# Experts' weighted sums on two column halves of the array, an output product over 128 rows, and output weights spread by ScalarE

**Profiler page.** The page is one execution under the profiler, slowest core; times in us unless marked ns, Lnnn a source line. Parts: engine busy times, 40 slices in busy tenths (PEclk is TensorE's granted clock), DMA queues, the critical chain, the costliest instruction groups (busy, mean ns, idle before and its releaser), DMA issues.

```text
span 1450.9 us, 25040 instructions
## 1 busy us (share of the span) xinstructions
PE 1301.9 (90%) x8203; PEld 951.2 (66%) x8203; DVE 1135.1 (78%) x1395; ACT 889.6 (61%) x2158; POOL 22.5 (2%) x20
## 2 busy tenths in 40 slices
PE   2665689999999999999999999999999999999894
PEld 1221257667776787668767777667776776788674
DVE  3499988989989998899978998799889987643220
ACT  2534327775777667765776567766786675656451
POOL 0000000000000000000000000000000000000000
PEclk9978769999999999999999999999999999999895
DMA  3321472456755585456545585555545674365302
GB/s 84 101 97 63 130 145 84 103 138 152 149 124 131 110 179 126 113 118 150 125 95 131 124 179 119 122 139 125 145 90 127 155 152 99 76 114 106 67 19 46
DMA packets 242729, 168.64 MB, mean 116 GB/s; under 512 B 175280, under 2 KB 212384, under 8 KB 242592
## 3 DMA queue, kind: packets, MB, share of 16 engines
q1 hardware_dynamic: 242592, 166.92, 49.6%
HBM read 120.21 MB, written 46.68 MB: 115 GB/s over the span
## 4 chain that ended last, share of the span: by engine, by line
PE 73%; issue 13%; DVE 6%; ACT 4%; DMA 3%; SPq 1%; POOL 0%; DVEq 0%; ACTq 0%; POOLq 0%
PE O L745 13%; PE Y L636 12%; PE S L721 9%; PE Q L710 8%; PE PT L731 7%; PE X L677 7%; PE X L687 5%; PE X L696 4%; DMA mixed_rows<-V 2%; PE X L669 2%; PE X L615 1%; PE X L660 1%; DVE nmax L1210 1%; ACT Pm L920 1%; DVE bx L1094 1%
## 5 line engine op out<-in xcount | busy, mean ns | idle before, releaser
L920 ACT ACTIVATE Pm<-S,nmax 128x256 f32<-128x256 f32 x512 | 238.0, 474 | 218.8 <-DVE nmax L1210 218.3
L1087 DVE TENSOR_TENSOR_SCAN bx<-dA,bx 128x1024 f32<-128x1024 f32 x128 | 293.3, 2292 | 13.5 <-DVE bx L1083 0.5
L1210 DVE TENSOR_REDUCE nmax<-S 128x2 f32<-128x512 f32 x256 | 170.9, 682 | 161.7 <-PE S L721 155.0
L636 PE MATMUL Y<-bx,cst 128*128 128x512 f32 x512 | 259.9, 637 | 27.7 <-DVE bx L1094 27.7
L745 PEld LDWEIGHTS O<-v,PTs 128*128 128x128 f32 x2048 | 255.2, 193 | 27.6 <-issue 23.4
L745 PE MATMUL O<-v,PTs 128*128 128x64 f32 x2048 | 263.5, 272 | 0.0
L636 PEld LDWEIGHTS Y<-bx,cst 128*128 128x128 f32 x512 | 94.8, 200 | 137.0 <-issue 94.5
L859 ACT ACTIVATE dA<-dt,a_neg 128x510 f32<-128x510 f32 x256 | 168.9, 717 | 23.5 <-DVE bx L1087 20.2
L731 PE MATMUL PT<-cst,Pm 128*128 128x128 f32 x1024 | 161.4, 280 | 19.1 <-ACT PTs L927 13.7
L731 PEld LDWEIGHTS PT<-cst,Pm 128*128 128x128 f32 x1024 | 116.4, 143 | 92.1 <-issue 85.8
L927 ACT ACTIVATE PTs<-PT 128x512 f32<-128x512 f32 x256 | 154.2, 602 | 19.8 <-PE PT L731 19.4
(11 more groups left out here) (125 smaller groups left out, 1325.8 us busy)
## 6 DMA issues: line engine op xcount, KB each, us to landing
Bb<-bc_rows SPq DMA_DIRECT2D x64, 512.0 KB, 4.8
Cb<-bc_rows SPq DMA_DIRECT2D x64, 512.0 KB, 5.9
mixed_rows<-V SPq DMA_DIRECT2D x64, 256.0 KB, 5.4
v<-mixed_rows SPq DMA_DIRECT2D x64, 256.0 KB, 5.5
attn_rows<-attn SPq DMA_DIRECT2D x64, 256.0 KB, 2.5
A2b<-attn_rows SPq DMA_DIRECT2D x64, 256.0 KB, 6.0
proj_rows<-V SPq DMA_DIRECT2D x32, 256.0 KB, 2.1
P<-proj_rows SPq DMA_DIRECT2D x32, 256.0 KB, 7.5
```

What stands on the lines that cost most here:

```text
L636: last = nc.tensor.matmul(Y[m][:, :], ident, bx[:, c % 3, j, :], start=False, stop=(c >= NCH - 2 and j == 1))
L920: last = nc.scalar.activation(Pm[:, i % 2, it, :], S[i % 2][:, it * L:(it + 1) * L], ACT.Exp, bias=nmax[:, i % 2, it:it + 1], accum_out=ls ...
L1087: nc.vector.tensor_tensor_scan(flat, dA[:, c % 2].rearrange("p j s t -> p (j s t)"), flat, 0.0, ALU.mult, ALU.add).then_inc(s_scan.sem, 1)
L1210: nc.vector.tensor_reduce(nmax[:, i % 2, :], S[i % 2][:, :].rearrange("p (i j) -> p i j", i=2), AX.X, ALU.max, negate=True).then_inc(s_mx. ...
```

**Timings so far.**

- time, median of 3: 1448.66 us (1447.98 to 1448.8)
- the profiled execution: 1452.65 us, span 1450.9 us
- mean granted TensorE clock: 0.955
- PE busy (x matmul passes): 1301.9 us, 90% (x8203)
- PE weight loads: 951.2 us, 66%
- DVE busy: 1135.1 us, 78%
- ACT busy: 889.6 us, 61%
- z matmuls, L687: x1024, 76.6 us, mean 231 ns
- zT copy, L908: x64, 67.7 us, mean 1058 ns

**Computes.**

```python
q = einsum('btc,hdc->bhtd', x, Wq);  k = einsum('btc,hdc->bhtd', x, Wk)
v = einsum('bthe,bted->bhtd', mix_v, einsum('btc,edc->bted', x, Wv))
attn = einsum('bhij,bhjd->bihd', softmax(q * scale @ k), v)
mask_o = one_hot(top_k(einsum('btc,hec->bthe', x, Wd), 2)).sum(axis=3)
res = einsum('bthe,bthd,efd->bthf', mask_o, attn, Wo)
return res.sum(axis=2)
```

**Patch.** The 8 experts are split into two groups of 4. A `z` product, one per group of rows, becomes two products with the same stationary operand `A2b` and 32 columns of `bdo` each; their results go to PSUM partitions 0 to 63 and 64 to 127. `zT` is 128 x 32 x 32 in place of 64 x 64 x 32, the copy from PSUM takes 128 x 256 elements in place of 64 x 512, `wo_t` holds two experts over its 128 rows, and `out` makes 4 products per block of 128 tokens with a contraction over 128 rows, in place of 8 over 64. The setup loads `Wo` in two transfers and turns it in one step in place of two. `spread` for the output goes from one VectorE instruction of 2048 elements per partition to eight ScalarE activations of 256, each with one column of `mask_o` as the scale; the transposition that writes `moT` now also waits for the spread of the sequence before. Most slots of the plan are laid down anew.

```diff
-        wo_t = sb("wo_t", [DH, NE, DM])
+        wo_t = sb("wo_t", [P, NE // 2, DM])
-        zT = sb("zT", [DH, 64, 32])
+        zT = sb("zT", [P, 32, 32])
...
-                        last = nc.tensor.matmul(X[0:DH, r * DH:(r + 1) * DH], A2b[:, 8 * j + r, :],
-                                                bdo[:, 8 * j + r, :, :].rearrange("p k e -> p (k e)"), start=True, stop=True)
+                        for half in range(2):
+                            last = nc.tensor.matmul(X[half * DH:(half + 1) * DH, r * 32:(r + 1) * 32], A2b[:, 8 * j + r, :],
+                                                    bdo[:, 8 * j + r, :, 4 * half:4 * half + 4], start=True, stop=True)
...
-                        for e in range(NE):
+                        for e in range(NE // 2):
                             last = nc.tensor.matmul(X[:, bb * P:(bb + 1) * P],
                                                     zT[:, 8 * e + 4 * bb:8 * e + 4 * bb + 4, :].rearrange("p g r -> p (g r)"),
-                                                    wo_t[:, e, :], start=(e == 0), stop=(e == NE - 1))
+                                                    wo_t[:, e, :], start=(e == 0), stop=(e == NE // 2 - 1))
...
-                    nc.scalar.activation(zT.rearrange("p (e g) r -> p r g e", e=NE)[:, 8 * j:8 * j + 8],
-                                         X[0:DH, :].rearrange("p (r g e) -> p r g e", r=8, e=NE), ACT.Copy).then_inc(s_zs.sem, 1)
-
+                    nc.scalar.activation(zT.rearrange("p (e g) r -> p r g e", e=NE // 2)[:, 8 * j:8 * j + 8],
+                                         X[:, 0:256].rearrange("p (r g e) -> p r g e", r=8, e=NE // 2), ACT.Copy).then_inc(s_zs.sem, 1)
+                elif name == "spread" and stage != "A0":
+                    s = a[0]
+
+                    act.wait_ge(s_z.sem, s_z.at(k, 4 * s))
...
+                    act.wait_ge(s_moT.sem, s_moT.at(k, s + 1))
+                    for d in range(8):
+                        last = nc.scalar.activation(bdo[:, :, d, :], moT[:, :, :], ACT.Copy, scale=mask_o[:, d:d + 1])
+                    last.then_inc(s_bdo.sem, 1)
...
+                    dve.wait_ge(s_bdo.sem, s_bdo.at(k, s))
                     nc.vector.transpose(moT[:, :, :].rearrange("p r e -> p e r"), mo[:, :, :]).then_inc(s_moT.sem, 1)
...
-                elif name == "spread":
-                    s = a[0]
-
-                    dve.wait_ge(s_z.sem, s_z.at(k, 4 * s))
...
-                    dve.wait_ge(s_moT.sem, s_moT.at(k, s + 1))
-                    nc.vector.tensor_tensor(bdo[:, :, :, :], grow(moT[:, :, :], 2, 8), grow(grow(mask_o, 1, 32), 3, NE),
-                                            ALU.mult).then_inc(s_bdo.sem, 1)
```

The plan, a few of its lines (slots of all engines, then of those that differ):

```diff
         plan(6.5, ("A2a", "spread", 0))
-        plan(7.0, ("A2a", "z", 0, 0), scalar=7.5)
-        plan(8.0, ("A2a", "z", 0, 1))
...
+        plan(7.5, ("A2a", "z", 0, 0))
+        plan(9.0, ("A2a", "z", 0, 1), scalar=9.5)
...
-        plan(18.0, ("M0", "norm"), sync=0.0, gpsimd=10.5)
-        plan(19.5, ("M0", "scale"))
-        plan(20.0, ("M0", "transpose"))
...
+        plan(0.0, ("M0", "norm"), gpsimd=3.0)
+        plan(14.0, ("M0", "scale"))
+        plan(16.5, ("M0", "transpose"))
```

More of the change, by code:

```diff
@@ L177, in build @@
         ws_stage, wd_stage = vst[:, 512:640], vst[:, 640:768]
-        wo_stage = vst[:, 768:1280].rearrange("p (e d) -> p e d", e=NE)
+        wo_stage = vst[:, 768:1280].rearrange("p (e x d) -> p e x d", e=NE // 2, x=2)
         wmod_stage = vst[:, 1280:2048]
@@ L185, in build @@
         SETUP_DVE = 18
-        N_STATE, N_HEADS = 12, 6
+        N_STATE, N_HEADS = 12, 7
         def bank(name):
@@ L250, in plan @@
                     PLAN[e].append((at.get(e, time), step))
-        plan(0.5, ("M2", "gate"), sync=0.0)
+        plan(0.5, ("M2", "gate"), sync=1.0)
         plan(0.5, ("M1", "start"))
[L254 to L257, removed]
+        plan(0.5, ("M2", "project"))
+        plan(2.0, ("M2", "residual"), sync=14.0, gpsimd=6.0)
+        plan(3.0, ("M2", "scale"))
@@ L258, in build @@
+        plan(3.5, ("M2", "transpose"))
         plan(0.0, ("A2a", "attn", 0))
-        plan(0.0, ("A2a", "store", 0, 3))
+        plan(2.0, ("A2a", "store", 0, 3))
         plan(2.0, ("A2a", "read", 0))
         plan(6.5, ("A2a", "spread", 0))
-        plan(7.0, ("A2a", "z", 0, 0), scalar=7.5)
-        plan(8.0, ("A2a", "z", 0, 1))
[L264 to L271, removed]
-        plan(8.5, ("A0", "rank", 4))
[L273 to L278, removed]
+        plan(7.5, ("A2a", "z", 0, 0))
+        plan(9.0, ("A2a", "z", 0, 1), scalar=9.5)
@@ new lines, in build @@
+        plan(10.0, ("A2a", "z", 0, 2), scalar=10.5)
+        plan(11.0, ("A2a", "z", 0, 3), scalar=10.5)
+        plan(11.5, ("A2a", "out", 0), sync=20.5)
+        plan(4.0, ("A0", "gates", 0))
+        plan(4.5, ("A0", "gates", 1))
+        plan(6.0, ("A0", "rank", 1))
+        plan(8.5, ("A0", "rank", 2))
+        plan(8.5, ("A0", "rank", 3))
+        plan(8.5, ("A0", "rank", 4))
+        plan(8.5, ("A0", "rank", 5))
+        plan(8.5, ("A0", "rank", 6))
+        plan(9.5, ("A0", "rank", 7))
@@ L279, in build @@
+        plan(9.5, ("A0", "top2"), scalar=8.5)
+        plan(5.5, ("A0", "values", 0))
+        plan(2.0, ("A0", "keep", 0))
         plan(6.5, ("A0", "values", 1))
         plan(3.0, ("A0", "keep", 1))
-        plan(8.5, ("A0", "values", 2))
+        plan(8.0, ("A0", "values", 2))
         plan(3.0, ("A0", "keep", 2))
[L283 to L287, removed]
@@ L288, in build @@
-        plan(12.5, ("A0", "mix", 0))
-        plan(9.0, ("A0", "put", 0))
-        plan(12.5, ("A0", "spread", 1))
[L291 to L295, removed]
+        plan(8.5, ("A0", "values", 3))
+        plan(3.5, ("A0", "keep", 3))
+        plan(10.0, ("A0", "turn"))
+        plan(4.5, ("A0", "refetch"))
+        plan(11.0, ("A0", "spread", 0))
@@ L296, in build @@
+        plan(12.0, ("A0", "mix", 0), scalar=11.5)
+        plan(5.5, ("A0", "put", 0))
+        plan(12.5, ("A0", "spread", 1))
+        plan(13.0, ("A0", "mix", 1), scalar=12.5)
+        plan(6.0, ("A0", "put", 1))
+        plan(14.0, ("A0", "spread", 2))
+        plan(13.5, ("A0", "mix", 2))
+        plan(6.5, ("A0", "put", 2))
         plan(14.5, ("A0", "spread", 3))
         plan(14.0, ("A0", "mix", 3), scalar=14.5)
-        plan(10.5, ("A0", "put", 3))
+        plan(8.5, ("A0", "put", 3))
@@ L299, in build @@
         plan(14.5, ("A0", "spread", 4))
         plan(14.5, ("A0", "mix", 4), scalar=15.0)
-        plan(13.0, ("A0", "put", 4))
-        plan(15.0, ("A0", "spread", 5))
+        plan(19.5, ("A0", "put", 4))
+        plan(15.5, ("A0", "spread", 5))
         plan(16.0, ("A0", "mix", 5), scalar=16.5)
[L304 to L308, removed]
@@ L309, in build @@
-        plan(19.0, ("A0", "mix", 7), scalar=19.5)
-        plan(24.0, ("A0", "put", 7))
-        plan(11.5, ("A0", "fetch", 0))
-        plan(28.0, ("A0", "fetch", 1))
-        plan(18.0, ("M0", "norm"), sync=0.0, gpsimd=10.5)
-        plan(19.5, ("M0", "scale"))
-        plan(20.0, ("M0", "transpose"))
-        plan(19.0, ("A2b", "attn", 1), sync=25.5)
-        plan(25.5, ("A2c", "store", 0, 0))
-        plan(31.5, ("A2c", "store", 0, 1))
-        plan(31.5, ("A2c", "store", 0, 2))
-        plan(2.5, ("A2b", "store", 1, 0))
@@ L321, in build @@
[L321 to L327, removed]
-        plan(22.5, ("A2b", "z", 1, 1), scalar=23.5)
[L329 to L339, removed]
-        plan(31.5, ("M0", "log"))
[L341 to L365, removed]
+        plan(12.0, ("A0", "put", 5))
+        plan(16.0, ("A0", "spread", 6))
+        plan(17.5, ("A0", "mix", 6), scalar=18.0)
@@ new lines, in build @@
+        plan(16.5, ("A0", "put", 6))
+        plan(16.5, ("A0", "spread", 7))
+        plan(19.0, ("A0", "mix", 7), scalar=19.5)
+        plan(22.5, ("A0", "put", 7))
+        plan(9.5, ("A0", "fetch", 0))
+        plan(26.0, ("A0", "fetch", 1))
+        plan(0.0, ("M0", "norm"), gpsimd=3.0)
+        plan(14.0, ("M0", "scale"))
+        plan(16.5, ("M0", "transpose"))
+        plan(17.0, ("A2b", "attn", 1), sync=28.0)
+        plan(22.0, ("A2c", "store", 0, 0))
+        plan(31.5, ("A2c", "store", 0, 1))
@@ new lines, in build @@
+        plan(28.5, ("A2c", "store", 0, 2))
+        plan(2.0, ("A2b", "store", 1, 0))
+        plan(7.0, ("A2b", "store", 1, 1))
+        plan(9.0, ("A2b", "store", 1, 2))
+        plan(11.0, ("A2b", "store", 1, 3))
+        plan(18.5, ("A2b", "read", 1))
+        plan(20.5, ("A2b", "spread", 1))
+        plan(21.0, ("A2b", "z", 1, 0), scalar=21.5)
+        plan(17.0, ("M0", "project", 0))
+        plan(22.5, ("A2b", "z", 1, 1), scalar=23.5)
+        plan(22.0, ("M0", "project", 1))
+        plan(25.5, ("A2b", "z", 1, 2), scalar=26.5)
@@ new lines, in build @@
+        plan(27.0, ("A2b", "z", 1, 3), scalar=27.5)
+        plan(29.0, ("A2b", "out", 1), vector=30.5, sync=31.5)
+        plan(20.5, ("M0", "conv", 0))
+        plan(22.0, ("M0", "silu", 0))
```

(106 more changed lines are left out.)

**After the run.** Change in run time: -2.4%.

The changed kernel takes 1414.56 us (median of 4 runs, 1412.56 to 1418.36) against 1448.73 us, a ratio of 0.976 with a 95% interval of 0.9728 to 0.9791: about 34 us faster. The profiled execution, the slowest of the four, took 1418.36 us, span 1416.6 us, at a mean granted clock of 0.957.

What follows compares the result with a forecast made beforehand. TensorE was taken as the bound: z steps add 45 to 68 us, the output product saves 30, net plus 15 to 38, and some 5 us of waits are added, giving 1478 us, range 1434 to 1500.

Steps and rivals of the forecast that it cites:

- What bounds the kernel: TensorE bounds the kernel where the change acts: busy 485.88 of 500 us, ScalarE 342.04 us.
- The saving in the output product: Output product: 16 passes for 32, 3.76 us to an estimated 1.88 us; 16 sequences give back 30 us.
- The z step: z products on TensorE: 32 passes for 16, 1.07 us to 1.7 to 2.1 us; 64 steps add 45 to 68 us.
- the sum: TensorE's z cost of 45 to 68 us less 30 us saved in the output product: net plus 15 to 38 us.
- the row: Output product's pass, 117 ns with 128 stationary columns, against 67 ns in z: a short pass seems to follow what is loaded.
- The way to the other side: Column halves of the array work side by side: z stays near 1.07 us, about 1422 us; chance of faster 0.24.
- ScalarE's part: Spread on ScalarE: 128 activations at 0.35 us, some 45 us, in blocks of about 3 us; some 5 us of TensorE waits.
- The copy to `zT`: ScalarE's copy of the z results falls from 1.06 us to perhaps 0.6, 29 us over 64.
- The new order of the steps: The plan's new slots are worth little, since only 14 us in 500 are idle.

**Why the prediction was wrong.**

The forecast was 1478 us, slower, with a range from 1434 to 1500 us and a chance of 0.24 for faster. The time was 1414.56 us against 1448.73 us, 2.4% faster (interval 2.1 to 2.7%).

**The main cause.** The output product needs half of its passes, since it contracts over 128 rows instead of 64: 16 passes and 1.79 us per sequence in place of 32 and 3.76 us, which over 16 sequences is 32 us on TensorE, an engine that is busy 97% of the steady stretch. The price that was feared for it, twice as many z products, is not charged: a z step takes 1.06 us for 32 passes where it took 1.07 us for 16. The column halves and the 128-row product alone, with nothing else of the change, gave a ratio of 0.9778, or 32 us. With the output product made twice in the changed kernel, which keeps everything else, 28 us came back (an estimated 23 to 33 by the intervals), while TensorE's idle time stayed at 153.3 us.

**What bounds the kernel.** TensorE was named as the bound, and that held: before and after it is busy 485 or 486 of 500 us, and moving the spread to ScalarE alone, which takes 34 us of work from VectorE, made the kernel slower (ratio 1.0036).

**The saving in the output product.** Forecast at 1.88 us a sequence and 30 us in all; the trace has 1.97 us and 32 us. This step was right.

**The z step: the step that failed.** It was said that each z step would go from 1.07 us to between 1.7 and 2.1 us, because a pass's time follows the columns that are loaded and loads don't run side by side; this put 45 to 68 us on TensorE, and with the 30 us saved a net of plus 15 to 38 us. In place of the 45 to 68 us the runs showed nothing: the step takes 1.06 us. That a pass mostly follows the loaded columns was right, that loads don't run side by side was not. With the loops exchanged, so that eight products in a row used the same column half, a step took 1.77 us, 55 ns a pass, just what was forecast, and the kernel took 1439.78 us. As the change orders them, lower half and upper half in turn, a pass costs 33 ns. The order of the two loops alone is worth 26 us.

**What the sum did with that price.** Even with a z step of 1.77 us the kernel was not slower than the one before: its ratio was 0.9941 (0.9913 to 0.9969). So the sum failed at a second place, in that it passed all of a step's length on to the time. With the loops exchanged the z products took 48.5 us more, but TensorE's idle time fell by 14.2 us and its other products took 10.6 us less, so the profiled execution was 23.7 us longer.

**How the row was misread.** That a short pass follows what is loaded was read from the output product's pass of 117 ns against 67 ns in the z step. But that pass both loads and moves 128 columns where z loads and moves 64, so it can't tell the two apart. A cleaner row was in the same chain of the kernel before, the product of probabilities and values (start and length in us, and 8 passes):

```profile
737.59 0.84 PE O L745 x8
```

Its passes load 128 and move 64 columns and take 105 ns, which bears the reading out. The way to the other side, that the two column halves work side by side, was named, with 1422 us, and then held unlikely on one comparison: a pass of the scores, which use two row halves of the array, takes 132 ns, and that isn't less than the 117 ns of a pass that loads 128 columns. But a scores pass moves 256 columns, and the query product shows what 256 columns cost without halves, 0.92 us for 4 passes or 230 ns. The scores' passes, with as many columns loaded and moved, were thus already 1.7 times as fast. The scores contract over 64 rows and the query product over 128, but that by itself doesn't shorten a pass: the output product's took 117 ns over 64 rows and 112 ns over 128. So that both halves work at once could be read from the profile, though no run here changed the scores. The comparison with 117 ns could not rule out loads side by side either: a scores pass has far more to move than a z pass. The Trainium skill, "TensorE: Matmul & The Clock Gate", in the table under "Why this matters for your kernels", states for products with few output rows that each output should be put at its own range of PSUM partitions, so that it lands in a distinct column group, as with row groups, where the products run concurrently. This trace agrees, 33 ns against 55 ns a pass. "TensorEngine Tiling (Array Packing)", also of the Trainium skill, states under Key Properties that different tiles can load weights and multiply in parallel; the 768 loads that fill 24.3 us with the halves in turn and 41.6 us with each half in a row agree with it, too.

**ScalarE's part.** A spread activation was put at 0.35 us. It takes 0.517 us from start to end and, as they overlap, 0.41 us at the pace of eight in a row: a block fills 3.3 us at 696 us into the run, near the 3 us that were forecast. The cost was put at some 5 us of TensorE waits: with the spread moved alone the kernel lost about 5 us (2 to 9), and with it put back on VectorE the changed kernel took 1404.75 us, about 6 us less by the ratios (an estimated 1 to 12). The size was right. The way there was right in the old slots, where TensorE's idle time rose from 149.0 to 155.7 us. In the new slots TensorE waits 5 us longer for the copies of the probabilities (28.9 us in place of 23.5), but its idle time as a whole is the same with the spread on either engine, 153.3 and 152.7 us; there it was busy 14.7 us longer with the same 8967 passes, in part at the lower clock. The copy to `zT` was put at 0.6 us and takes 0.635 us.

**The new slots.** The new order of the steps was taken as worth little; alone it gave a ratio of 0.9983 (0.9968 to 0.9999). On top of the halves it may be worth more: halves and new slots together gave 0.9716, the halves alone 0.9778 (0.9742 to 0.9815). The ratios of the halves, of the spread on ScalarE and of the new slots, each alone, multiply to 0.9778 x 1.0036 x 0.9983 = 0.980, a little above the measured 0.976.

**What stays open.** Both with the loops exchanged and with the output product made twice, TensorE's other products took some 10 us less than in the changed kernel. The changed kernel's trace, of the slowest of its four executions, has four stretches at the lower clock between 400 and 1240 us and those two have none; the shortfalls of its granted clock there, added up over windows of 2 us, come to an estimated 8.5 us of work at full speed. Whether the lower clock belongs to the kernel or to the one execution that was profiled is not shown.

**What to carry to other kernels.**

Where a product fills only half of the output partitions, put neighbouring products on the two halves in turn: here doubling their number then cost nothing (1.06 us a step in place of 1.07), and the later contraction could use all 128 rows. The order matters as much as the split; the same products half by half were 26 us slower. And before ruling out that parts of the array work side by side, compare a pass with one that moves the same number of columns without halves, not with one that loads or moves other numbers of columns. A price on the bounding engine is also not the price in time: of 48.5 us more in the z products, 24 us came out, as some of it filled time in which TensorE would have waited.

**What the runs showed of the hardware that was not expected.**

Loads of 128x64 weights into the two column halves overlap as well as the products do: 32 loads and 32 products of 32 moving columns took 1.06 us in turn and 1.77 us half by half, with each single load at 138 ns in both. Moving columns matter less than loaded ones at this size: with 64 loaded columns a pass took 67 ns with 64 moving columns and 55 ns with 32, while 128 loaded and 64 moving columns took 105 ns.

A short wait can go with a loss longer than itself. Where TensorE waited 1.14 us behind ScalarE's 3.3 us block, after 5.96 busy us in 7, the granted clock stood at 0.50, its lower level of 1.2 GHz, from 704 to 706 us, and two passes that take 1.02 us elsewhere took 1.92 us. This came with all four such waits in the changed kernel's trace and with none of four in the trace of the kernel that makes the output product twice, where the clock stayed at 1.00 after a wait of 1.14 us and 5.86 busy us in 7.
